# A decoder layer on eight cores: FFN weights scaled and split on VectorE instead of GpSimd, earlier; context rows ahead of the cross weights; gate projection ahead of the up transposes

## The diff under test

The FFN's three pieces are scaled and low-split on VectorE instead of GpSimd. A piece's high split waits for those score chunks alone whose columns it overwrites, not for all four. In the stream the context rows 3 to 6 stand ahead of the four cross-attention weight pieces, and their splits stand together. In the FFN the gate projections are interleaved with the transposes of the up half, instead of following them.

```diff
@@ -55,7 +55,7 @@
         if CTX_FIRST <= p < CTX_FIRST + CTX_PIECES:
             now.append(("cols", p - CTX_FIRST))
         by_turn.append(now)
-    last = [("xq", 0), ("xq", 1), ("xk", 0), ("xk", 1)] + [("rows", j) for j in range(3, ROW_PIECES)]
+    last = [("rows", j) for j in range(3, ROW_PIECES)] + [("xq", 0), ("xq", 1), ("xk", 0), ("xk", 1)]
     return by_turn, last + [("ffn", j) for j in range(3)]
 
 
@@ -74,7 +74,7 @@
 
 
 def low_engine(k):
-    return None if whole(k) else "pool" if k[0] in ("o", "cols", "ffn") else "dve"
+    return None if whole(k) else "pool" if k[0] in ("o", "cols") else "dve"
 
 
 def count_on(engine_of, k):
@@ -307,7 +307,8 @@
             if k[0] == "rows":
                 return ROWS_IN[k[1]][1]
             if k[0] == "ffn":
-                return xs_mm, CHUNKS
+                last_column = PIECE * (k[1] + 1) - 1
+                return xs_mm, sum(DC * at <= last_column for at in CHUNK_AT)
             if k[0] == "cols" or k[1] < 2:
                 return None
             return {"q": (q_mm, k[1] - 1), "k": (qk_mm, 2 * (k[1] - 1)), "v": (v_mm, k[1] - 1), "o": (o_mm, k[1] - 1)}[k[0]]
@@ -384,19 +385,11 @@
             pool.wait_ge(half_set, 1)
             deviation(1)
 
+            deviation(2)
+
             pool.wait_ge(ffn_rows_in, 16)
-            for j in range(3):
-                k = ("ffn", j)
-                pool.wait_ge(*landing(k))
-                w = raw_of(k).rearrange("p (c d) -> p c d", c=PIECE // s_ffn[j].shape[-1])
-                pool.tensor_tensor(w, w, s_ffn[j].unsqueeze(1).to_broadcast(w.shape), ALU.mult).then_inc(ffn_scaled, 1)
-            low(("ffn", 0))
-            low(("ffn", 1))
-            deviation(2)
-
             pool.wait_ge(xb_cast, 1)
             pool.tensor_tensor(xq[:, 1, :], x_bf, inv_x[:, 1, :], ALU.mult).then_inc(smooth, 1)
-            low(("ffn", 2))
             deviation(3)
 
         @block.scalar
@@ -480,19 +473,17 @@
             pt_copy(PAIRS - 1)
             at_high_last(0)
             at_high_last(1)
-            high(("rows", 3))
-            high(("rows", 4))
+            for j in range(3, ROW_PIECES):
+                high(("rows", j))
             for j in range(2):
                 act.wait_ge(x1t_mm, j + 1)
                 nc.scalar.copy(x1t[:, 2 * j:2 * j + 2, :].rearrange("p c t -> p (c t)"), x1t_bank[j][:, 0:S])\
                     .then_inc(x1t_out, 1)
-            high(("rows", 5))
             act.wait_ge(consts_in, 48)
             for c in range(DC):
                 act.wait_ge(xq_mm, c + 1)
                 nc.scalar.activation(qt[:, c, :], q_bank[c][:, 0:P], ACT.Identity, bias=bq[:, c:c + 1])\
                     .then_inc(xq_out, 1)
-            high(("rows", 6))
             for c in range(DC):
                 act.wait_ge(qp_mm, c + 1)
                 nc.scalar.copy(qp[:, 0, c, :], qp_bank[c][:, 0:P]).then_inc(qp_hi, 1)
@@ -512,19 +503,19 @@
                 w = TILES_OF[j] * P
                 nc.scalar.copy(ptx[:, j % 2, 0, 0:w], xp_bank[j % 2][:, 0:w]).then_inc(xp_hi, 1)
 
+            high(("ffn", 0))
+            high(("ffn", 1))
             exp_context(0)
             exp_context(1)
             xp_high(0)
+            high(("ffn", 2))
             xp_high(1)
             exp_context(2)
             exp_context(3)
             act.wait_ge(gneg_done, 1)
             nc.scalar.activation(gw, gneg, ACT.Exp).then_inc(gw_done, 1)
             xp_high(2)
-            high(("ffn", 0))
             xp_high(3)
-            high(("ffn", 1))
-            high(("ffn", 2))
 
             act.wait_ge(magic_set, 1)
             nc.scalar.activation(warm[:, 1:2], warm[:, 0:1], ACT.Silu)
@@ -655,10 +646,19 @@
             moments(1)
             for half in HALF_ROW:
                 scaled(x1[:, half], o_bank[:, half]).then_inc(x1_done, 1)
-            low(("rows", 3))
-            low(("rows", 4))
-            low(("rows", 5))
-            low(("rows", 6))
+            def scale_ffn(j):
+
+                k = ("ffn", j)
+                dve.wait_ge(*landing(k))
+                w = raw_of(k).rearrange("p (c d) -> p c d", c=PIECE // s_ffn[j].shape[-1])
+                nc.vector.tensor_tensor(w, w, s_ffn[j].unsqueeze(1).to_broadcast(w.shape), ALU.mult)\
+                    .then_inc(ffn_scaled, 1)
+
+            for j in range(3, ROW_PIECES):
+                low(("rows", j))
+            dve.wait_ge(ffn_rows_in, 16)
+            scale_ffn(0)
+            scale_ffn(1)
             for c in range(DC):
                 dve.wait_ge(qp_hi, c + 1)
                 nc.vector.tensor_tensor(qp[:, 1, c, :], qp_bank[c][:, 0:P], qp[:, 0, c, :].bitcast(F32),
@@ -666,6 +666,7 @@
 
             dve.wait_ge(cb_mm, 1)
             ch.step(nc.vector.tensor_scalar(cb, cb_bank[:, 0:1], XSCALE, None, ALU.mult))
+            scale_ffn(2)
 
             def chunk_max(j):
                 dve.wait_ge(xs_mm, j + 1)
@@ -689,8 +690,10 @@
             chunk_max(0)
             chunk_max(1)
             group_bias(0)
+            low(("ffn", 0))
             chunk_max(2)
             xp_low(0)
+            low(("ffn", 1))
             chunk_max(3)
             group_bias(1)
             xp_low(1)
@@ -700,6 +703,7 @@
             ch.step(nc.vector.reduce_max(xtop, gmax, AX_X))
             ch.settle()
             nc.vector.tensor_scalar(gneg, gmax, xtop, None, ALU.subtract).then_inc(gneg_done, 1)
+            low(("ffn", 2))
             xp_low(2)
             xp_low(3)
             dve.wait_ge(x_exp, CHUNKS)
@@ -1052,10 +1056,10 @@
 
             for j in range(2):
                 transpose_quantised(0, j, quant_gate, gate_t_bank, gate_t_mm)
-            for j in range(2):
-                transpose_quantised(1, j, quant_up, up_t_bank, up_t_mm)
-            for j in range(2):
-                project_quantised(0, j, gate_out)
+            project_quantised(0, 0, gate_out)
+            transpose_quantised(1, 0, quant_up, up_t_bank, up_t_mm)
+            project_quantised(0, 1, gate_out)
+            transpose_quantised(1, 1, quant_up, up_t_bank, up_t_mm)
             for j in range(2):
                 project_quantised(1, j, up_out)
             keep_clock(10)
```

## The computation

```python
x = layernorm(x + self_attn(x))          # causal, 32 heads of 128, q/k/v/o projections, x: 4 x 256 x 512
q = x @ Wq + bq; k = ctx @ Wk + bk       # ctx: 4 x 1601 x 512
x = layernorm(x + softmax(q @ k.T / sqrt(512)) @ ctx)
qg, sg = quant(bf16(x) * inv_gate); qu, su = quant(bf16(x) * inv_up)   # round to +-127 by row
gate = (qg @ w_gate.T) * sg * s_wgate;  up = (qu @ w_up.T) * su * s_wup    # 512 -> 256
inter = bf16(clip(silu(gate) * up, -10, 10))
qi, si = quant(inter * inv_inter)
x = layernorm(x + (qi @ w_down.T) * si * s_wdown)                      # 256 -> 512
```

## Where the time went without the edit

| | before |
|---|---|
| time, median of 3 runs (lowest to highest) | 243.42 us (243.07 to 243.6) |
| span of the profiled execution, slowest core (all cores) | 241.7 us (237.6 to 241.7) |
| TensorE products busy | 224.8 us, 93% |
| VectorE busy | 149.7 us, 62% |
| ScalarE busy | 143.3 us, 59% |
| GpSimd busy | 71.8 us, 30% |
| mean granted TensorE clock, slowest core | 0.969 |
| last product of the cross-attention ends at | 220.84 us |

### One profiled run, no edit

The page is one execution under the profiler, slowest core; times in us unless marked ns, Lnnn a source line. Parts: engine busy times, 40 slices in busy tenths (PEclk is TensorE's granted clock), DMA queues, the critical chain, the costliest instruction groups (busy, mean ns, idle before and its releaser), DMA issues.

```text
span 241.7 us, 4273 instructions; the slowest of 8 cores (237.6 to 241.7 us)
## 1 busy us (share of the span) xinstructions
PE 224.8 (93%) x1647; PEld 205.4 (85%) x1650; DVE 149.7 (62%) x312; ACT 143.3 (59%) x268; POOL 71.8 (30%) x37
## 2 busy tenths in 40 slices
PE   6699899999999999999999999999999897899680
PEld 2389889999999999999999999999996797787350
DVE  0157974859586685858467484846663736248844
ACT  2358856758576675858667685856776430374310
POOL 0001523061716346170420303032130019034600
PEclk9679999999999999999999999999999999799996
DMA  5999999687979879997884738585572061000001
GB/s 105 281 311 343 336 323 296 194 247 203 283 219 235 262 253 267 309 303 224 274 275 158 261 115 247 186 231 188 171 241 62 0 194 69 1 3 0 0 1 43
DMA packets 14612, 46.62 MB, mean 193 GB/s; under 512 B 1792, under 2 KB 3456, under 8 KB 14464
## 3 DMA queue, kind: packets, MB, share of 16 engines
q1 hardware_dynamic: 14592, 46.35, 63.0%
HBM read 46.08 MB, written 0.26 MB: 192 GB/s over the span
## 4 chain that ended last, share of the span: by engine, by line
PE 78%; DVE 7%; issue 5%; DMA 3%; POOL 2%; ACT 2%; SPq 1%; POOLq 0%; DVEq 0%; ACTq 0%
PE bank L790 61%; PE bank L798 8%; DMA raw<-w_stream 3%; PE bank L966 3%; PE bank L874 3%; DVE w_lo L559 2%; PE bank L847 1%; ACT w_hi L408 1%; POOL cols_lo L373 1%; DVE small L681 1%; DVE small L716 1%; PE bank L998 1%; POOL raw L398 1%; PE bank L911 1%; DVE small L639 1%
## 5 line engine op out<-in xcount | busy, mean ns | idle before, releaser
L790 PE MATMUL bank<-w_hi,xt 128*128 128x256 f32 (+1 forms) x416 | 81.6, 287 | 0.1
L373 POOL TENSOR_TENSOR w_lo<-raw,w_hi 128x1024 fp32r<-128x1024 f32 x16 | 39.2, 2448 | 126.5 <-ACT w_hi L408 126.5
L559 DVE TENSOR_TENSOR w_lo<-raw,w_hi 128x1024 fp32r<-128x1024 f32 (+1 forms) x54 | 64.9, 1227 | 14.1 <-ACT w_hi L408 12.6
L408 ACT CAST w_hi<-raw 128x1024 fp32r<-128x1024 f32 (+1 forms) x70 | 71.3, 1043 | 1.4 <-DMA raw<-w_stream 1.3
L790 PEld LDWEIGHTS bank<-w_hi,xt 128*128 128x128 f32 x416 | 66.4, 189 | 0.7 <-DVE w_lo L559 0.2
L790 PE MATMUL bank<-w_lo,xt 128*128 128x256 f32 (+1 forms) x208 | 58.8, 283 | 0.0
L790 PE MATMUL bank<-xt,w_hi 128*128 128x256 f32 x248 | 46.5, 285 | 0.0
L790 PEld LDWEIGHTS bank<-xt,w_hi 128*128 128x128 f32 x248 | 39.0, 189 | 1.5 <-issue 0.2
L790 PEld LDWEIGHTS bank<-w_lo,xt 128*128 128x128 f32 x208 | 39.2, 188 | 0.2
L790 PE MATMUL bank<-xt,w_lo 128*128 128x256 f32 x124 | 34.7, 280 | 0.0
L586 DVE TENSOR_TENSOR at<-bank,at 128x256 fp32r<-128x256 f32 x15 | 6.4, 424 | 35.9 <-ACT at L435 35.9
(11 more groups left out here) (122 smaller groups left out, 281.9 us busy)
## 6 DMA issues: line engine op xcount, KB each, us to landing
raw<-w_stream SPq DMA_DIRECT2D x70, 512.0 KB, 5.8
raw<-ctx_cols SPq DMA_DIRECT2D x6, 512.0 KB, 7.5
raw<-ctx_rows SPq DMA_DIRECT2D x6, 512.0 KB, 4.3
rows<-ffn_rows SPq DMA_DIRECT2D x1, 1152.0 KB, 10.2
x_f<-x_cols SPq DMA_DIRECT2D x2, 256.0 KB, 5.4
raw<-w_stream SPq DMA_DIRECT2D x2, 256.0 KB, 5.4
x_own<-x_rows SPq DMA_DIRECT2D x1, 256.0 KB, 10.0
raw<-ctx_rows SPq DMA_DIRECT2D x1, 256.0 KB, 3.9
```

The costliest lines, as they stand in the source:

```text
L373: pool.tensor_tensor(lo, raw_of(k)[:, split_cols(k)], hi.bitcast(F32), ALU.subtract).then_inc(lo_done["pool"], 1)
L408: nc.scalar.copy(parts(k)[0], raw_of(k)[:, split_cols(k)]).then_inc(hi_done["act"], 1)
L559: nc.vector.tensor_tensor(lo, raw_of(k)[:, split_cols(k)], hi.bitcast(F32), ALU.subtract).then_inc(lo_done["dve"], 1)
L790: ins = nc.tensor.matmul(out_, lhs(a, st), rhs(b, st), start=start and k == 0, stop=stop and k == n - 1)
```

## Forecast, written ahead of the run

The last 60 us were taken as bound by a serial chain of small VectorE steps and TensorE products, disturbed by GpSimd. Gains 2.0 + 1.3 + 0.95 + 0.6 = 4.85 us, less 0.2, gave 238.8 us, between 237.6 and 240.9.

## Timing with the edit

Run time went down by 1.1%.

The kernel became faster: 241.83 us median against 243.6 us before in fresh runs beside it, a ratio of 0.9885 with a 95% interval from 0.9857 to 0.9912, so 2.8 us less (2.1 to 3.5), where 4.6 us were forecast. On the forecast's base of 243.42 us that is 240.6 us, near the upper end of its range. The medians are over all runs and the ratio over the fast ones alone, because in some executions the cores of a die run slower at a lower clock.

What follows compares the result with a forecast made beforehand.

Steps and rivals of the forecast that it cites:

- the main cause: Last 60 us: GpSimd's work disturbs the serial chain of small VectorE steps and TensorE products; removing it there saves time.
- the sum: Gains of 2.0, 1.3, 0.95 and 0.6 us, together 4.85 us, before 0.2 us taken off for VectorE's added work.
- the three places: Subtraction before the context transposes, two-element operation before the last context addition, up quantisations: each delayed by GpSimd work.
- This margin is thin, so I take off little: 0.2 us.: VectorE's added scalings end near 197.2, just before the first context scores need the query's low part at 197.65; cost 0.2 us.
- the shorter up quantisations: FFN: without the down weight's split on GpSimd, the two up quantisations take 0.7 us instead of 1.57.
- the gate projection pulled ahead: FFN: with this and the shorter up quantisations, the up projection should end about 0.6 us earlier.
- the addition: Last context addition, delayed from TensorE's end at 220.84 to 221.82 by the held two-element operation; gain 0.95 us.
- the 2.0 us of idle time: TensorE's wait before the context transposes at 206.18, behind the held one-element subtraction, goes away; gain 2.0 us.
- the 1.3 us of clock: Twelve 450-column products after that idle time took 3.85 us instead of 2.54 at lower clock; probable gain 1.3 us.

## Looking back

### Why the prediction was right in the main cause and too large in the sum

**The main cause held.** The kernel is faster because GpSimd's long products no longer lie beside VectorE's one- and two-element steps, on which TensorE waits. With three GpSimd products of 2.4 us, whose results nobody reads, put back at those places, the gain was gone: 1.0035 of the time before, against 0.9885 without them; a one-element subtraction took 1.49 us instead of 0.16 and ended with GpSimd's product. The kernel before shows the same by itself: the two cores on which this subtraction took under 0.4 us ended the last context product 31.09 and 31.28 us after the first layernorm's statistics, the five on which it took 1.48 to 1.78 us after 32.41 to 32.67.

**It is not the move to VectorE as such.** The forecast credited the absence of GpSimd, and took the move for the means. With the scaling and splitting on GpSimd again, but in the changed order and with the early start, the kernel took 0.9891 of before: GpSimd was then done at 210.4 us on the slowest core, ahead of two of the three places, and held the subtraction by 0.3 to 0.8 us instead of the 1.3 to 2.0 us on six cores before. Against that, VectorE was spared the wait for the weights. Either way the coincidence is gone, or nearly so.

**The step that failed first: "This margin is thin, so I take off little: 0.2 us."** The forecast had the weights landing near 195 to 196 us and the second scaling done near 197.2, which is 11.0 us after the first layernorm's statistics and 0.45 us before the scores need the query's low parts. On the slowest core the second piece took 5.59 us to land, the scaling ended 12.0 us after the statistics, TensorE waited 0.72 us, and the scores began 0.86 us late; on another core it waited 1.18 us. Those two cores had the longest spans, 238.7 and 238.4 us against 236.0 to 237.0 for the rest, but only in part for this reason: they also reached the first layernorm later, at 187.26 and 186.51 us against 185.3 to 186.2. With the scalings moved behind the query's splits no core waited, and the kernel took 0.9822 of before in one comparison and 0.9857 in another, instead of 0.9885: 0.7 to 1.5 us of the missing 1.8, by the middle of intervals that touch or overlap. The traces show the wait gone; how much of it arrives in the time is not settled.

**The second: the shorter up quantisations and the gate projection pulled ahead were to end the up projection "about 0.6 earlier".** For the projection the sign was wrong. Once GpSimd's product is gone from the quantisation, the up half is ready when the gate half's transposes end; the changed order, gate projections interleaved with up transposes, then puts its last transposes behind the gate projections. The stretch from the last context product to the product of gate and up took 9.17 us on the eight cores, and 8.55 to 8.58 us with the interleaving undone. On the core from which the forecast was read it had taken 10.46 us. Of the 1.90 us down to 8.56, the addition gave 0.95 and the quantisations (1.57 to 0.62 us) the other 0.95; the interleaving took 0.6 back. On four other cores the stretch had taken 11.65 to 11.81 us, and the rest of their gain was the clock.

**The third: the 2.0 us of idle time and the 1.3 us of clock were read from one core.** TensorE's idle time ahead of the context transposes was 1.97 us there, 1.27 to 1.57 us on five cores and 0.18 us or none on two. The twelve 450-column products took 4.20 us from the first's start to the last's end on that core, and 2.70 to 2.73 us on the seven others. Four of those ran at the lower clock later instead, in the FFN, where it was granted at 0.56 to 0.60. In the profiled execution after the change it stayed at 1.00 on all eight cores through the scores and the projections. So a gain of that size came on five cores, in another place on four of them; the forecast had the clock's share about right for a wrong reason. The core read was the slowest through its own loss, and the next one limits the gain: it reached the first layernorm 1.37 us later, never ran at the lower clock in this part and ended at 240.9 us. Its two stretches took 32.41 and 10.46 us, where cores of the changed kernel that did not wait took 31.00 and 9.17. An estimate from these rows leaves it 238.2 us: 3.5 us less than 241.7, before any wait for weights, where the forecast had 4.85.

With the interleaving and the scalings' early place undone together the kernel took 0.9817 of before, 4.5 us less. That this meets the 4.6 us forecast for the change is luck in part, since the forecast's sum held a gain from the interleaving that was a loss, and the losses of one core.

### What to carry to other kernels

Before work is moved off GpSimd, look at which small VectorE steps begin while a GpSimd product runs, and end with it; moving the product in time can serve as well as moving it to another engine. A wait for a transfer that is put in front of a critical step in an engine's order has to be sized by the slowest landing over all cores, or be put behind that step. An interleaving chosen against a late operand should be looked at again once the operand is no longer late. Losses read from the slowest core alone do not add up to the gain: the next core, with other losses, sets the new time.

### What the runs showed of the hardware

- A VectorE operation on a single element can take 2.18 us beside GpSimd instead of 0.16: it is held until the running GpSimd product ends (207.71 and 207.70 us with the product put in on purpose). On the eight cores of the kernel before it took 0.16 to 2.18 us. Between two GpSimd products that follow each other directly VectorE got through (the subtraction ended at 205.17, 2.4 us into 4.75 us of two splits).
- Not every form is held: beside a GpSimd product that held the subtraction, a reduction of two elements took 0.15 us and a one-element scaling 0.21 us. A two-element scaling was held in the kernel before, for 1.99 us beside a GpSimd split instead of 0.23, and a two-element product of two tensors took 2.38 us beside an added GpSimd product instead of 0.16.
- TensorE's clock fell to its lower level, 1.2 GHz, at different places on different cores of the same execution: in the context scores on one (0.53 granted from 206.2 to 209.7), in the FFN on four (0.56 on the core shown). It also fell behind a wait for a transfer: after 1.42 us of waiting on one core of the kernel without the interleaving the clock was granted at 0.54 from 199.5 to 203.1, and the stretch from the first score to the last context product took 1.5 us longer than on a core that did not wait.
